# Sorted expert layer in 32-slot blocks, four to a unit, with twelve blocks' weights fetched by register-addressed transfers

## The edit

Blocks have 32 slots: 8 own and 19 further ones, 27 in all, in seven units of four (the last has three). A unit's first block is always a further one, addressed in `w_exp1` by a register on TensorE. The others are own blocks, or, from unit 2 on, "copy" blocks: SyncE reads the expert's number into a register and moves its weights from HBM into one of two sets of three buffers, up weights (1 MB) and down weights (0.5 MB) apart. The counts behind the sorting have 9 thresholds where they had 4, the slot numbers are made in four pieces, and buffers of the stage have moved.

```diff
-BLK = 64
+BLK = 32
+PER = P // BLK
 MORE = (2 * N - E1 * (BLK + 1)) // BLK + E1
-UNITS = MORE
+FULL_MAX = (N - 1) // BLK
 SLOTS1 = (E1 + MORE) * BLK
+UNITS = -(-SLOTS1 // P)
...
+def blocks_of(u):
+
+    own = PER - 1
+    if u < 2:
+        return [("more", u)] + [("own", own * u + i) for i in range(own)]
+    if u == 2:
+        return [("more", 2), ("own", 2 * own), ("own", 2 * own + 1), ("copy", 3)]
+    first = PER * (u - 2)
+    return [("copy" if m > first else "more", m) for m in range(first, min(first + PER, MORE))]
...
+            sp.wait_ge(more_ready, 1)
+            sp.wait_ge(proj_mm[1], 2)
+            sp.wait_ge(residt_mm, 1)
+            for u in range(2, UNITS):
+                if u >= 4:
+                    sp.wait_ge(up1_mm, u - 1)
+                copied = [(i - 1, sp.value_load(more_expert[0:1, m:m + 1], min_val=0, max_val=E1 - 1))
+                          for i, (kind, m) in enumerate(blocks_of(u)) if kind == "copy"]
+                for i, e in copied:
+                    sp.dma_start(up_buf[u % 2][i], a["w_exp1"][bass.ds(e, 1), :, 0:4 * F1]).then_inc(ld_copy_up[u % 2], 16)
+                if u == 2:
+                    sp.wait_ge(xslot1_mm, 4)
+                if u >= 4:
+                    sp.wait_ge(down1_mm, u - 1)
+                for i, e in copied:
+                    sp.dma_start(down_buf[u % 2][i], a["w_exp1"][bass.ds(e, 1), :, 4 * F1:W1_COLS]).then_inc(ld_copy_down[u % 2], 16)
...
             def up1(u):
...
+                if copies_of(u):
+                    pe.wait_ge(ld_copy_up[u % 2], 16 * copies_until(u))
                 for c in range(2):
                     for kk in range(2):
-                        for half, w in halves(u, kk * 2 * F1 + c * F1, F1):
-                            at = u * P + half
-                            x = mm(bank[2 * (u % 2) + c][half:half + BLK, :], x_slot1_v[:, kk, at:at + BLK], w, kk == 0, kk == 1,
-                                   tile_position=(0, half))
+                        for i in range(len(blocks_of(u))):
+                            to, at = BLK * i, u * P + BLK * i
+                            x = mm(bank[2 * (u % 2) + c][to:to + BLK, :], x_slot1_v[:, kk, at:at + BLK],
+                                   up_weights(u, i, kk * 2 * F1 + c * F1), kk == 0, kk == 1, tile_position=(0, to))
...
+                if copies_of(u):
+                    pe.wait_ge(ld_copy_down[u % 2], 16 * copies_until(u))
                 for k in range(F1 // P):
-                    for half, w in halves(u, 4 * F1 + k * D, D):
-                        x = mm(bank[5][half:half + BLK, 0:D], act1_t[u % 2][:, P * k + half:P * k + half + BLK], w,
-                               k == 0, k == F1 // P - 1, tile_position=(0, half))
+                    for i in range(len(blocks_of(u))):
+                        to = BLK * i
+                        x = mm(bank[5][to:to + BLK, 0:D], act1_t[u % 2][:, P * k + to:P * k + to + BLK],
+                               down_weights(u, i, k * D), k == 0, k == F1 // P - 1, tile_position=(0, to))
```

More of the change, by code:

```diff
@@ L55 @@
 K_ID, K_IND, K_REV16, K_E32, K_REV8, K_SLOT, K_KEY = 0, 128, 256, 272, 288, 300, 304
-K_E64, K_JUMP, K_FULL, K_IOTA, K_CUM, K_SLOT1 = 308, 316, 324, 328, 344, 360
-NCONST = 376
+K_BLK, K_JUMP, K_FULL, K_IOTA, K_CUM, K_SLOT1 = 308, 316, 324, 334, 354, 370
+NCONST = 378
+def blocks_of(u):
[6 more added lines that the diff above has]
+    return [("copy" if m > first else "more", m) for m in range(first, min(first + PER, MORE))]
 def audio_tower(nc: bass.Bass, a: dict, out: bass.AP):
@@ L89, in audio_tower @@
         before = sb("before", NT * NP, bf16)
+        with ExitStack() as first:
+            stage_up_c = first.enter_context(nc.sbuf_tensor("stage_up_c", [P, 4 * F1], f32))
         resid = sb("resid", 2 * NP)
@@ L94, in audio_tower @@
         route16 = sb("route16", 64, bf16)
-        more_expert = sb("more_expert", 16, mybir.dt.int32)
+        more_expert = sb("more_expert", 20, mybir.dt.int32)
+        turned_all = sb("turned", 2 * N)
+        stage_up_a = sb("stage_up_a", 4 * F1)
         prob_hi, prob_lo = (sb(f"prob_{part}", 480, f32r) for part in ("hi", "lo"))
@@ L116, in audio_tower @@
             lane_to = first.enter_context(nc.sbuf_tensor("lane_to", [P, P * HD], f32r))
+        x_slot1 = sb("x_slot1", 2 * SLOTS1)
+        with ExitStack() as first:
+            stage_down = first.enter_context(nc.sbuf_tensor("stage_down", [P, 6 * 2 * F1], f32))
         place1 = sb("place1", NT * SLOTS1, f32r)
         xt_hi, xt_lo = (sb(f"xt_{part}", NT * D, f32r) for part in ("hi", "lo"))
-        x_slot1 = sb("x_slot1", 2 * SLOTS1)
         y1_parts = [t[:, 0:D] for t in (prob_hi, prob_lo)]
@@ L153, in audio_tower @@
         h5 = carve(arena, 5120, 2, N)
-        turned = carve(sb("turned", 2 * N), 0, 2, N)
+        turned = carve(turned_all, 0, 2, N)
         crossed = carve(arena, 0, 2, N)
@@ L191, in audio_tower @@
         back1 = [carve(back1_all, i * N, N) for i in range(BACKS)]
[L192 to L197, removed]
+        wgt_part = [carve(arena, 1280, N), carve(w_sum, 0, N)]
+        wgt_slot = [carve(arena, 1600 + 16 * i, UNITS) for i in range(3)]
+        gate1 = [carve(arena, 1648 + i * F1, F1) for i in range(2)]
+        act1 = [carve(arena, 2672 + i * F1, F1) for i in range(2)]
+        act1_t = [carve(arena, 3696 + i * F1, F1) for i in range(2)]
+        slot_id1 = arena[:, 2672:2672 + SLOTS1]
+        up_buf = [[extra_up[:, :], stage_up_c[:, :], extra[:, 0:4 * F1]],
+                  [stage_up_a[:, :], arena[:, 4720:4720 + 4 * F1], extra[:, 4 * F1:8 * F1]]]
+        down_buf = [[stage_down[:, i * 2 * F1:(i + 1) * 2 * F1] for i in range(3 * r, 3 * r + 3)] for r in range(2)]
         resid_tok = carve(w_proj0, 0, NT, P, 2)
@@ L202, in audio_tower @@
         x_slot1_v = carve(x_slot1, 0, 2, SLOTS1)
-        mask16, full16 = carve(route16, 0, NT, E1), carve(route16, 32, 4)
+        mask16, full16 = carve(route16, 0, NT, E1), carve(route16, 24, FULL_MAX)
         cum16 = carve(route16, 40, 2 * E1)
@@ L212, in audio_tower @@
         ld_exp1 = sem("ld_exp1")
+        ld_copy_up = [sem(f"ld_copy_up{i}") for i in range(2)]
+        ld_copy_down = [sem(f"ld_copy_down{i}") for i in range(2)]
         stored = sem("stored")
@@ L271, in unit_slots, with copies_of, copies_until @@
         def unit_slots(u):
-            return P if u < E1 else BLK
+            return BLK * len(blocks_of(u))
+        def copies_of(u):
+            return sum(kind == "copy" for kind, _ in blocks_of(u))
+        def copies_until(u):
+            return sum(copies_of(v) for v in range(u % 2, u + 1, 2))
         block = ctx.enter_context(nc.Block())
@@ L378, in _ @@
                    allow_small_or_imprecise_dtypes=True).then_inc(slot_ids, 1)
-            pool.wait_ge(ff2_mm, 4)
-            g.iota(slot_id1.rearrange("p (u h i) -> p u h i", h=2, i=BLK), [[BLK, UNITS], [-E1 * BLK, 2], [1, BLK]], base=E1 * BLK + 1,
-                   channel_multiplier=0, allow_small_or_imprecise_dtypes=True).then_inc(slot_ids1, 1)
             attention(1, 8)
+            pool.wait_ge(weighted_ready[1], 4)
+            own, first_more = P - BLK, E1 * BLK + 1
+            pairs = slot_id1[:, 0:2 * P].rearrange("p (u s) -> p u s", s=P)
+            trios = slot_id1[:, 0:3 * P].rearrange("p (u s) -> p u s", s=P)
+            for dst, pattern, base in ((trios[:, :, 0:BLK], [[BLK, 3], [1, BLK]], first_more),
+                                       (pairs[:, :, BLK:P], [[own, 2], [1, own]], 1),
+                                       (slot_id1[:, 2 * P + BLK:3 * P - BLK], [[1, P - 2 * BLK]], 2 * own + 1),
+                                       (slot_id1[:, 3 * P - BLK:SLOTS1], [[1, SLOTS1 - 3 * P + BLK]], 3 * P - BLK + 1)):
+                g.iota(dst, pattern, base=base, channel_multiplier=0, allow_small_or_imprecise_dtypes=True).then_inc(slot_ids1, 1)
         @block.scalar
@@ L900, in _ @@
             dve.wait_ge(count_mm, 1)
-            v.tensor_tensor(full16[0:E1, :], bank[4][0:E1, 0:1].to_broadcast([E1, 4]), const[0:E1, K_FULL:K_FULL + 4], ALU.is_gt)\
+            v.tensor_tensor(full16[0:E1, :], bank[4][0:E1, 0:1].to_broadcast([E1, FULL_MAX]), const[0:E1, K_FULL:K_FULL + FULL_MAX],
+                            ALU.is_gt)\
                 .then_inc(full_ready, 1)
@@ L909, in _ @@
             v.scalar_tensor_tensor(out=jump, in0=rank1, scalar=float(BLK), in1=per_token(K_JUMP), op0=ALU.is_gt, op1=ALU.mult)
-            then(v.tensor_tensor(slotval, rank1, per_token(K_E64), ALU.add))
+            then(v.tensor_tensor(slotval, rank1, per_token(K_BLK), ALU.add))
             then(v.tensor_tensor(slotval, slotval, jump, ALU.add))
@@ L924, in _ @@
             dve.wait_ge(pos1_ready, 1)
-            dve.wait_ge(slot_ids1, 1)
+            dve.wait_ge(slot_ids1, 4)
             def place_slots(c):
@@ L960, in act_times @@
                     dve.wait_ge(act1t_mm, u - 1)
+                else:
```

(33 more changed lines are left out.)

## What the kernel has to compute

```python
scores = softmax(x @ gate_w.T)                 # x: 320 x 256, 8 experts
topk_ids, topk_w = grouped_topk(scores)        # 2 experts per token, weights normalised
gu = einsum('th,eih->tei', x, w13_weight)      # w13: 8 x 1024 x 256
gate, up = gu[..., :512], gu[..., 512:]
act = silu(gate) * up * combine[:, :, None]    # combine: the two weights per token
out = einsum('tei,ehi->th', act, w2_weight)    # w2: 8 x 256 x 512
h = h + out
```

## Where the time went without the edit

| | |
|---|---|
| time, median of 3 | 248.35 us (246.51 to 248.86) |
| profiled execution | 247.26 us, span 245.5 us |
| TensorE busy | 228.4 us (93%) |
| VectorE busy | 114.0 us (46%) |
| ScalarE busy | 70.2 us (29%) |
| HBM read | 52.50 MB, 215 GB/s over the span |
| chain that ended last | TensorE 64%, DMA 5%, VectorE 3% |

### Profiler output for the unedited kernel

The page is one execution under the profiler, slowest core; times in us unless marked ns, Lnnn a source line. Parts: engine busy times, 40 slices in busy tenths (PEclk is TensorE's granted clock), DMA queues, the critical chain, the costliest instruction groups (busy, mean ns, idle before and its releaser), DMA issues.

```text
span 245.5 us, 4393 instructions
## 1 busy us (share of the span) xinstructions
PE 228.4 (93%) x1767; PEld 141.7 (58%) x1767; DVE 114.0 (46%) x337; ACT 70.2 (29%) x133; POOL 14.6 (6%) x26
## 2 busy tenths in 40 slices
PE   6999999897999799998989899999999999999992
PEld 1578477564877354464555668667556555445461
DVE  5300619899943405021023496349548444443342
ACT  4422645301005612110223610265132222222220
POOL 4014000001600000000010002000000000000000
PEclk9999999999999999999999998879999999999998
DMA  6999997089679169499999999300000000000002
GB/s 152 417 416 421 419 419 332 5 308 423 220 299 421 44 231 429 129 427 396 401 437 421 425 425 419 150 0 3 0 0 3 0 1 0 3 0 3 0 0 53
DMA packets 8086, 53.09 MB, mean 216 GB/s; under 512 B 1181, under 2 KB 1629, under 8 KB 3076
## 3 DMA queue, kind: packets, MB, share of 16 engines
q1 hardware_dynamic: 7908, 52.70, 53.5%
q10 hardware_dynamic: 160, 0.13, 0.2%
HBM read 52.50 MB, written 0.33 MB: 215 GB/s over the span
## 4 chain that ended last, share of the span: by engine, by line
PE 64%; DMA 5%; DVE 3%; ACT 1%; issue 1%; POOL 1%; SPq 0%; DVEq 0%
PE bank L1023 60%; DMA ring<-in_w_exp 5%; PE bank L1481 2%; PE bank L1398 1%; DVE arena L856 1%; POOL arena L365 1%; ACT L431 1%; SPq L291 0%; PE bank L1336 0%; ACT prob_hi L557 0%; DVE w_proj L1016 0%; DVE resid L756 0%; PE bank L1391 0%; PE bank L1282 0%; DVE arena L839 0%
## 5 line engine op out<-in xcount | busy, mean ns | idle before, releaser
L1023 PE MATMUL bank<-w_exp,x_slot 128*64 (+1 forms) x136 | 32.5, 594 | 0.0
L1023 PE MATMUL bank<-ring,arena 128*32 128x256 f32 (+1 forms) x336 | 29.0, 452 | 2.0 <-DVE arena L856 1.3
L1023 PE MATMUL bank<-mean_w 128*128 128x512 bf16 x100 | 27.7, 412 | 1.0 <-POOL mean_w L345 1.0
L1023 PEld LDWEIGHTS bank<-w_exp,x_slot 128*64 128x64 f32 x136 | 10.3, 137 | 17.0 <-issue 16.1
L1023 PEld LDWEIGHTS bank<-ring,arena 128*32 128x32 f32 x336 | 12.8, 109 | 11.4 <-issue 8.5
L1023 PE MATMUL bank<-w_exp,arena 128*64 (+1 forms) x136 | 17.5, 385 | 0.5
L1023 PEld LDWEIGHTS bank<-mean_w 128*128 128x128 bf16 x100 | 10.2, 107 | 13.1 <-issue 5.2
L856 DVE COPY arena<-bank 128x512 f32<-128x512 f32 x8 | 5.2, 686 | 24.3 <-PE bank L1336 24.3
L961 DVE TENSOR_TENSOR arena<-bank,arena 128x512 f32<-128x512 f32 (+1 forms) x9 | 6.2, 690 | 19.6 <-PE bank L1023 19.6
L1023 PE MATMUL bank<-normed,w_qkv 128*128 128x320 f32 x48 | 13.9, 440 | 0.0
L1023 PEld LDWEIGHTS bank<-w_exp,arena 128*64 128x64 f32 x136 | 9.7, 136 | 6.0 <-issue 2.1
(11 more groups left out here) (220 smaller groups left out, 367.8 us busy)
## 6 DMA issues: line engine op xcount, KB each, us to landing
ring<-in_w_exp SPq DMA_DIRECT2D x24, 1024.0 KB, 11.5
w_exp<-in_w_exp SPq DMA_DIRECT2D x8, 1536.0 KB, 18.7
ring<-in_w_exp SPq DMA_DIRECT2D x8, 512.0 KB, 8.9
extra<-in_w_exp SPq DMA_DIRECT2D x2, 1024.0 KB, 9.7
ring<-in_w_conv SPq DMA_DIRECT2D x1, 1920.0 KB, 8.0
w_qkv<-in_w_qkv SPq DMA_DIRECT2D x1, 1536.0 KB, 11.2
w_proj<-in_w_proj SPq DMA_DIRECT2D x1, 1024.0 KB, 13.3
extra_up<-in_w_exp SPq DMA_DIRECT2D x1, 1024.0 KB, 12.7
```

Source lines behind the costliest of these rows:

```text
L1023: return nc.tensor.matmul(o, w, x, start=start, stop=stop, **kw)
```

## Forecast, written ahead of the run

HBM transfers were to bound the second expert layer: unit 6's up weights at 228.5 us, plus 16.3 to the end, 1 for register reads and 2 for the clock, gave span about 248, time 250.0 us, range 245 to 256.

## Measured

New time over old: 1.020, so slower.

The changed kernel takes 252.62 us (median of 4, 251.88 to 254.09) beside 247.8 us for the kernel before (median of 4, 246.51 to 248.86). The ratio is 1.020, with a 95% interval of 1.015 to 1.025: slower by about 2%. In a second measurement on another chip it was 253.28 us against 247.01 us, a ratio of 1.022 (1.016 to 1.028). Medians are over all executions of a kernel; ratios leave out the slow ones, which took over 1.5% more than its fastest. The profiled execution of the changed kernel took 253.34 us, with a span of 251.6 us.

What follows compares the result with a forecast made beforehand.

Steps and rivals of the forecast that it cites:

- The mechanism: Second expert layer: twelve blocks of 1.57 MB from HBM turn it transfer-bound, 11 us per unit against 6.75 us of matmuls.
- The likeliest outcome: Whole kernel: time within 1% of the kernel before, chance 0.43.
- what had 0.40: Whole kernel: slower than the kernel before by over 1%, chance 0.40.
- The gain: Second expert layer: seven units for nine remove 13.5 us of TensorE work; by that alone span about 231.5 us.
- The cost: After the last dispatch, about 186.8 us: 17.8 MB remain at 0.42 MB/us, unit 6's up weights arriving near 228.5 us.
- The 3 us that it had added at the end: Added to about 245 us: 1 us for register reads before the transfers, 2 us for TensorE's clock when idling.
- 16.3 us: From the last unit's up matmuls to the end, read from the kernel before and added to 228.5 us.
- the 2 us of the prediction: Second expert layer: TensorE idles over 4 us per unit, so its granted clock falls, costing 2 us.
- Its rival: Last chain, matmuls of some 11 us: clock at its lower level throughout, 257 us; within the 0.40 for slower.
- What a gain needs: Second expert layer: being faster needs the transfers to start before the last dispatch; faster by over 1% had 0.17.

## Afterwards

### Why the prediction was right

The forecast was no change, 250.0 us in a range of 245 to 256, and the kernel took 252.62 us. The mechanism and the range were right. The likeliest outcome, within 1% (0.43), was not: 2% slower lies in what had 0.40.

**The main cause.** The change turned a stage that TensorE bounds into one that transfers bound. It fetches twelve blocks' weights from HBM, 18.9 MB, of which 17.8 MB stand in SyncE's queue behind its wait for the last dispatch. Taking those blocks' weights from SBUF, with no transfer and no lookup of their expert, the kernel took 233.97 us, 18.7 us less than the changed kernel's 252.62; within the two traces the stretch from unit 2's to unit 6's up matmuls shrank by 18.3 us, from 45.2 to 26.9. Making the same transfers without using them left TensorE's pace untouched (6.73 us per unit), and the stream alone ran from 187 to past 232 us, at 0.41 to 0.42 MB/us once it was under way. TensorE needs what the stream brings, so it takes the stream's pace, 11.3 us per unit.

**The gain was sized rightly.** The prediction took 13.5 us for two units fewer and read from the first expert layer that four 32-slot blocks side by side cost no more than two 64-slot halves. It took the weights to be in SBUF by about 153 us; windows of 1 us show their last bytes until about 156 us, which changes nothing in the sum. With the weights from SBUF the profiled span was 231.9 us against the forecast of about 231.5. 32 matmul records of four blocks took 3.62 us, as 16 of two halves had (3.61). The Trainium skill says in "TensorEngine Tiling (Array Packing)", under "Key Properties", that tiles operate independently and can load weights and multiply in parallel; the trace agrees with 0.59 us for each of four matmuls that start within 0.02 us of each other.

**The cost was sized rightly in kind, a little low in size.** It added up the stream's bytes at 0.42 MB/us from the end of the last dispatch. By that the up weights of units 3, 4, 5 and 6 would arrive near 197.5, 208.5, 219.5 and 228.5 us; their matmuls started at 201.2, 213.8, 225.0 and 235.2 us. At the last unit it was 6.6 us too early. The 3 us that it had added at the end, 1 for register reads and 2 for the clock, covered nearly half of this, which is in part luck. Of the 6.6 us:

- 1.6 us stand at the front: the first transfer behind the last dispatch was issued at 188.4 us in place of 186.8. In the profiled execution the first six float32 matmuls, at 6.5 us, took 4.38 us in place of 2.84, in code that the change doesn't touch. A second trace of the changed kernel has 4.68 us there; those of its five variants have 2.84 us, as that of the kernel before. Whether this belongs to single executions or to the changed kernel is open.
- 1.4 us: the three register reads ahead of unit 3's up transfers and the issue between them put these 2.7 us behind the first down transfer, whose 0.52 MB last 1.2 us at the stream's rate.
- 2.1 us are in a hole of the stream. Unit 5's down weights wait for buffers that TensorE frees only with unit 3's down matmuls, at 222.5 us, and unit 6's up weights stand behind them in the same queue. From 222 to 228 us the stream moved 215, 332 and 279 GB/s in windows of 2 us, where it had moved about 420. The prediction took the stream to be unbroken. When all register reads were made first, unit 3 started early, but the kernel still took 253.05 us: the lead was lost at just this wait, with TensorE idle for 5.07 us ahead of unit 6.
- some 1.5 us are left: 0.3 us by which the forecast was rounded down (its own rate gives 228.8 us), and smaller dips, to 274 GB/s at 192 to 194 us and 381 and 391 at 210 to 214.

From unit 6's up matmuls to the end the prediction took 16.3 us from the trace of the kernel before; that of the changed kernel has 251.6 - 235.15 = 16.45 us.

**The sum in measured terms.** Of the 6.1 us by which the profiled span grew, 1.2 us had come before unit 2. Behind it two units fewer give -13.5 us; against that stand 12.9 us of waits for up weights, 4.6 us by which three up steps ran longer (5.1 to 5.3 us, not 3.62), and 0.8 us of small gaps: +4.8 us, as measured between unit 2's start and the last unit's (45.24 us for four steps, 40.47 us for six). The last 0.1 us is behind that.

**The clock.** The prediction put 2 us on TensorE idling. The granted clock did fall, from 1.00 to an average of 0.66 to 0.72 in windows of 5 us behind each idle stretch of 2.6 us or more in this trace: single matmul records of 1.06 us at the 1.2 GHz level and of 0.59 us at 2.4 GHz. The Trainium skill says in "TensorE: Matmul & The Clock Gate", under "What's actually happening", that the slow clock is the default and that activity releases it; the trace agrees, with the clock back at 1.00 by the end of each up step. Of the 4.6 us by which three up steps ran longer, most is hidden, since TensorE waits for the next transfer anyway. But unit 4's step (5.34 us in place of 3.62) is in the chain that ended last, as the three down transfers wait for the matmuls behind it: 1.7 us. With idle matmuls in the waits the clock stayed at 1.00, and the stretch from unit 2 to unit 6 took 43.6 us, where two traces of the changed kernel have 45.2 and 45.5. The time was 252.56 us beside 253.28, a difference inside the scatter. So the 2 us of the prediction fit the traces, and the times neither confirm nor exclude them. They were worked out from the clock in the kernel's last stretch (0.93), though, and not from this path, so that the size is right is partly luck. Its rival, a clock at the lower level for the whole last chain and 257 us, didn't happen: the last unit's up matmuls took 3.63 us in this trace. In the second they began at the lower level and took 5.0 us, and the clock was at 1.00 in the windows behind them.

**What a gain needs was named, and reached in part.** The prediction said that a gain needs the transfers to start before the last dispatch. Only the down weights of units 2 and 3 need that wait: their buffers share their place with operands of the dispatch, the one-hot matrices and the tokens split in two parts. Unit 3's up weights just stood behind it in the in-order queue. Issued ahead of it, 3.15 MB left the critical stretch and the kernel took 244.84 us, beside 252.62 us for the changed one. The gain in the trace, 7.2 us between the starts of unit 2 and the last unit, is close to 3.15 / 0.42 = 7.5 us. Whether it beats the kernel before isn't shown: that took 243.93 to 249.75 us on the same chip, this one 244.03 to 250.42.

### What to carry to other kernels

Before a resident operand is replaced by a streamed one, divide the bytes per step by the rate that the trace shows for the same load: here 4.7 MB at 0.42 MB/us is 11.2 us, against 6.75 us of matmuls, and a double buffer can't mend that. A double buffer also ties the queue to the engine that frees it: once that engine ran late here, the stream had a hole that cost 2.1 us. Then look at what stands in front of the first transfer in its queue: a wait that only a few of the transfers need holds up everything behind it. A saving on the engine that bounds a stage is worth only what the next resource leaves, and a test that keeps the new order but takes the data from where it already lies (234 us here) shows at once how the two halves of a change are divided.

### What the runs showed of the hardware

- Transfers into SBUF at 0.41 to 0.42 MB/us, on DMA engines busy for 100% of the time, didn't lengthen TensorE's matmuls: 3.62 us per up step and 6.73 us per unit, with and without them. The Trainium skill gives 425 GB/s for a 16 MB load from HBM issued from GpSimd ("DMA: Bandwidth & Descriptors", "Measured"); this 17.8 MB stream, issued from SyncE in pieces of 0.5 and 1 MB, ran at 411 to 419 over stretches of 10 us once it was fed without a break.
- A register read by SyncE with what belongs to it cost about 0.7 us (2.7 us between the first down transfer and unit 3's first up transfer, with three reads; 0.5 us without). Made first, ahead of all transfers, the reads let unit 3 start 1.5 us sooner after unit 2, and the time stayed at 253.05 us.
- Behind idle stretches of 4.2 to 4.4 us, and of 2.63 us, TensorE's granted clock was at the 1.2 GHz level for part of the following step, even when it had been busy for 8 us before. For unit 4 the first matmuls still ran at full clock, 0.61 us, and the fall came behind them. Behind an idle stretch of 2.60 us in the second trace of the changed kernel it didn't fall.
